# A graph network with an eigensolver on eight cores: the update row of a Householder loop taken from ScalarE's scaled row, the side work of the search divided anew, the tail graph by graph

## The chip, the cores and the metric

The kernel runs on the 8 cores of one Trainium2 chip. Each core computes 16 of the 128 graphs of the batch and, for itself, the whole eigendecomposition that all graphs share. The metric is the time of one execution in device microseconds (us), that of the slowest core. Engines are called PE (TensorE, the matmul engine), DVE (VectorE), ACT (ScalarE), POOL (GpSimd) and SP (SyncE, which issues the transfers).

## The reference

Two pre-normalised residual layers over `x` (128 graphs, 120 nodes, 512 features) and one adjacency matrix `adj` (120 x 120):

```python
h = relu(layernorm(x))
Ln = dinv[:, None] * (diag(degv) - A) * dinv[None, :]      # the same for all graphs
_, U = eigh(Ln)                                            # 120 x 120
out = relu((U^T h) @ W1 + b1) @ W2 + b2
# non-local block on out: softmax(theta^T maxpool(phi)) applied to maxpool(g), then wo, batchnorm
z = bn(wo(...)) + out
x = x + U z + z
h = relu(layernorm(x))
z_l, z_g, v = h @ W_lang^T, h @ W_grav^T, h @ W_V^T
K = w * row_norm(relu(cos(z_l)) * mask) + (1 - w) * row_norm(exp(-dist2(z_g) / 2s^2) * mask)
x = x + (K @ v) @ W_O^T
```

## The kernel before

The program has two blocks.

**The eigensolver.** First a Householder loop of 118 steps (j = 0 to 117, lines 364 to 528) brings the scaled Laplacian to tridiagonal form. Every step works on a row that gets one element shorter: `rest` has 119 - j elements. A step is a cycle over four engines. DVE takes the current row `x` (`row_even` and `row_odd` by turns), forms its square sum (L474), from it the scalar `nbeta` (L493), the column `vcol` (L498), and the reciprocals `pair_inv` (L504). PE multiplies the matrix with the column `xcol` (L259, result `hh_y`) and with `vcol` (L263, `hh_p`), multiplies the collected transformation `qt` (L268, `hh_r`) and copies the matrix into the update's accumulator (L271). DVE forms the dot product `vy` (L508, a multiply with an accumulator read behind it), then the small scalars `cs`, `half`, `vyh`, `nt` and `nh` (L511 to L520). ACT scales `hh_y` to `ys` (named y_scaled in the trace, L372) and the first row of x to `vn_row` (L373). Then DVE writes the next row (L525, waits for `ys` and `nt`) and after it the update row `u` (L528, waits for `nh`). The next row leads to the next step's L474; `u` leads to PE's two rank-one products (L275, L276), to ACT's copy of the matrix (L378), and to the next step's L259. ACT then scales `hh_r` (L382), POOL subtracts it from `qt` (L195), and PE's L268 needs that. Behind L271 stand two, behind L276 three matmuls on zeros (`warm`, L63), whose result nobody reads. All engines work strictly in the order of the program, so the place of a line in a step is the place in its engine's queue.

Then a search finds the 120 eigenvalues by counting negative pivots in three rounds (`for it in range(ROUNDS + 1)`). A round is a recursion of 59 steps on DVE (L655 and L658, twice each), signs (L675), a matmul over them and one over the middle pivots on PE (L305, L309), and then DVE's `total` (L681). `SIDE_OF` gives PE and ACT side work in each of the three rounds, ahead of that round's L305 in PE's queue: products of weights and, per graph, normalisation, transposes (L1107) and the first layer (L1119). DVE has side work of its own between its last sign and L681, in `beside_pairing(it)`: in round 0 two widths and a variance, in round 1 the norm of the batch normalisation and a row of small preparations (L613 to L627), in round 2 the gate scalars (`dve_gate`, L1330 to L1335, six operations each waiting for the one before), one reciprocal (L630), a memset and a copy. In round 0 DVE also waits for the placing matmuls (L314, L318) before L698. POOL's part of the normalisation runs ahead by `SCALED_BY`. The eigenvectors and their signs follow.

**The graphs.** A second block handles the 16 graphs in quads of four, as a pipeline of 16 slots per quad; the first layer (steps 0 to 7 per graph) of one quad runs beside the second layer (pieces with names like L0, GG, V3, KT, O0) of the quad before. DVE's part opens with constants (L1719 to L1724), then the first `xo` (L1735). The last quad's tail: DVE mixes the two kernels per graph (`mix`, L1858), PE runs WARM_LAST matmuls on zeros and transposes the four results into one bank (L1583, piece KT), ACT copies them in one instruction (L1670), PE multiplies with the values (L1588, pieces O0 to O3), DVE adds the residual (L1874) and SP stores.

Of the kernel before, what the change touches and what calls it, by code (L numbers as in the profile page):

```python
# [7 lines left out]
ACT = mybir.ActivationFunctionType  # L8
# [9 lines left out]
P = 128  # L18
# [33 lines left out]
WARM_SOLVES, WARM_SIGNS, WARM_TAIL, WARM_END, WARM_LAST = 76, 12, 18, 6, 12  # L52
# [13 lines left out]
def eigensolver(nc, outer, ctx, adj, keep, front, prep):  # L66
# [11 lines left out]
    def bank(name, own):  # L78
# [18 lines left out]
             "vy", "nt", "ys", "p", "nh", "u", "vcn", "r", "vyh", "qm", "qt", "upd", "mat", "first", "begin"]  # L97
# [3 lines left out]
        "vy", "vyh", "nt", "nh", "vcn")}  # L101
# [49 lines left out]
    with ExitStack() as own:  # L151
# [204 lines left out]
        def _(act):  # L356
# [49 lines left out]
        def _(dve):  # L406
# [59 lines left out]
            for j in range(STEPS):  # L466
# [60 lines left out]
                dve.wait_ge(hh["nh"], n)  # L527
                V.scalar_tensor_tensor(u_row[:, rest], x[0:1, rest], c["nh"][0:1, 0:1], ps_p[0:1, rest],  # L528
# [75 lines left out]
            def beside_pairing(it):  # L604
# [6 lines left out]
                elif it == 1:  # L611
# [12 lines left out]
                    for side, dd in ((0, 0), (1, 1)):  # L624
                        also(V.tensor_tensor(row(2 + side), at(diag_row, dd), edge, ALU.subtract))
# [1328 lines left out]
```

## Time and profile before

| what | value |
|---|---|
| runs, us | 827.48, 827.76 (median), 840.75 |
| profiled execution, us | 826.76 |
| its span on the slowest core, us | 824.4 |
| spans of the eight cores, us | 816.9 to 824.5 |
| granted TensorE clock, mean of the span per core | 0.958 to 0.964 |
| busy share of the span | PE 89%, PEld 64%, DVE 79%, ACT 41%, POOL 24% |
| Householder loop | 8.8 to about 334 us, its first eight steps to 34 us |
| search, vectors and signs | to 486 us |
| graphs | to 824.5 us |

The span runs from the first to the last instruction of one core; the execution's time adds what lies around it (2.4 us here). Start times below count from the span's start. PEld is the loading of weights, which overlaps PE. A busy share is an average over stages with different limits and tells nothing of which wait ends last. DVE's durations overlap: an instruction may start before the one ahead of it has ended, if it doesn't need its result.

### The profile page before, as it was taken

The page shows a single profiled execution, that of the slowest core. Times are in us where ns is not written, and L with a number is a line of the kernel's source. Part 1 is how long each engine was busy: PE and PEld are TensorE (multiplying, and loading weights), DVE is VectorE, ACT ScalarE, POOL GpSimd, SP SyncE. Part 2 cuts the span into 40 slices and gives each one's busy share as a digit, 9 for nine tenths or more (in the row PEclk, how much of TensorE's full clock was granted, in tenths as well). Part 3 has the DMA queues.
Part 4 walks back from the last instruction along what each step waited for, and adds up shares of the span by engine and source line. Part 5 has one row for each costly group of instructions (what it writes and reads, how often), then busy time and mean ns, then how long its engine had stood idle before and what let it go on. Part 6 is the DMA issues. An engine that isn't in the chain of part 4 may idle for free. (4 is left out here: it accounts for less than half of the span.)

```text
span 824.4 us, 15536 instructions; the slowest of 8 cores (816.9 to 824.5 us)
## 1 busy us (share of the span) xinstructions
PE 736.1 (89%) x3968; PEld 523.6 (64%) x3968; DVE 648.7 (79%) x4407; ACT 336.9 (41%) x1066; POOL 201.5 (24%) x709
## 2 busy tenths in 40 slices
PE   8999999999999999767587588899999999999897
PEld 5766666666677777455444355567757766776484
DVE  7899999999999999998999866653775477546524
ACT  3444544444444444472825003433343334433221
POOL 3455555555444444321300000000000000000000
PEclk9999999999999999888878699999999999999999
DMA  8500000000000000010300030000003001200101
GB/s 174 123 2 2 2 2 2 2 2 2 2 2 2 2 2 2 1 51 1 103 1 0 1 81 15 1 1 0 1 1 96 1 0 37 60 1 0 49 1 48
DMA packets 11218, 18.05 MB, mean 22 GB/s; under 512 B 2441, under 2 KB 3075, under 8 KB 11131
## 3 DMA queue, kind: packets, MB, share of 16 engines
q1 hardware_dynamic: 11131, 17.07, 8.1%
q8 instruction: 32, 0.52, 0.3%
q14 instruction: 55, 0.45, 0.2%
HBM read 13.14 MB, written 3.93 MB: 21 GB/s over the span
## 5 line engine op out<-in xcount | busy, mean ns | idle before, releaser
L63 PE MATMUL hh_warm<-idle 128*128 128x256 bf16 x682 | 122.9, 289 | 0.0
L63 PEld LDWEIGHTS hh_warm<-idle 128*128 128x128 bf16 x682 | 60.7, 103 | 19.2 <-issue 1.3
L372 ACT ACTIVATE y_scaled<-hh_y,off_and_ab_inv 120x119 f32<-120x119 f32 (+58 forms) x118 | 36.8, 312 | 74.5 <-DVE junk_y L508 74.5
L658 DVE SCALAR_TENSOR_TENSOR pivot_table<-q_inv,fold_noff,pivot_table 120x12 f32<-120x12 f32 (+1 forms) x354 | 64.5, 224 | 0.0
L1432 POOL TENSOR_TENSOR rs<-ve,half_power 120x1 f32<-120x1 f32 x16 | 8.8, 548 | 221.5 <-DVE ve L1774 221.5
L275 PE MATMUL hh_matrix<-u_row,vn_row 1*120 1x120 f32 x236 | 56.6, 320 | 6.9 <-DVE u_row L528 3.8
L364 ACT ACTIVATE hh_c_norm<-hh_c_s,half_power 120x1 f32<-120x1 f32 x118 | 34.8, 295 | 61.6 <-DVE junk L474 61.6
L655 DVE RECIPROCAL q_inv<-pivot_table 120x12 f32<-120x12 f32 (+1 forms) x354 | 59.6, 209 | 0.1
L275 PEld LDWEIGHTS hh_matrix<-u_row,vn_row 1*120 1x120 f32 x236 | 34.3, 183 | 38.0 <-DVE u_row L528 38.0
L195 POOL TENSOR_TENSOR qt<-qt,q_add 120x120 f32<-120x120 f32 x118 | 53.1, 450 | 14.9 <-ACT q_add L382 8.4
L259 PE MATMUL hh_y<-mat_a,hh_c_xcol 120*120 120x120 f32 x236 | 56.2, 321 | 0.4 <-POOL hh_c_xcol L203 0.4
L259 PEld LDWEIGHTS hh_y<-mat_a,hh_c_xcol 120*120 120x120 f32 x236 | 35.1, 188 | 18.5 <-ACT mat_a L378 10.5
L271 PE MATMUL hh_matrix<-mat_a,ident 120*120 120x120 f32 x236 | 45.7, 276 | 0.0
L276 PE MATMUL hh_matrix<-vn_row,u_row 1*120 1x120 f32 x236 | 44.8, 270 | 0.0
L378 ACT ACTIVATE mat_a<-hh_matrix 120x118 f32<-120x118 f32 (+58 forms) x118 | 26.0, 221 | 41.7 <-PE hh_matrix L276 41.7
L1119 PE MATMUL lap_s<-w,front_ht 128*120 128x128 f32 x128 | 24.3, 350 | 20.1 <-ACT y_all L1073 19.7
L382 ACT ACTIVATE q_add<-hh_r,hh_c_vcn 120x120 f32<-120x120 f32 x118 | 42.0, 356 | 0.0
L1638 ACT ACTIVATE prob<-bank,nmax 128x256 f32<-128x256 f32 x64 | 29.5, 473 | 23.3 <-DVE nmax L1746 23.3
L1670 ACT ACTIVATE z_t<-bank 128x480 f32<-128x480 f32 x32 | 18.0, 576 | 48.7 <-PE bank L1552 24.1
L1119 PEld LDWEIGHTS lap_s<-w,front_ht 128*120 128x120 f32 x128 | 21.0, 244 | 23.6 <-issue 23.0
L271 PEld LDWEIGHTS hh_matrix<-mat_a,ident 120*120 120x120 f32 x236 | 35.6, 192 | 0.0
L276 PEld LDWEIGHTS hh_matrix<-vn_row,u_row 1*120 1x120 f32 x236 | 35.1, 187 | 0.0
(489 smaller groups left out, 2072.3 us busy)
## 6 DMA issues: line engine op xcount, KB each, us to landing
front_x<-in_x SPq DMA_DIRECT2D x1, 3840.0 KB, 23.6
x<-in_x SPq DMA_DIRECT2D x16, 240.0 KB, 4.9
out<-x SPq DMA_DIRECT2D x16, 240.0 KB, 2.8
raw<-in_L_gnn_W_lang SPq DMA_DIRECT2D x1, 1024.0 KB, 6.1
raw<-in_L_gnn_W_grav SPq DMA_DIRECT2D x1, 1024.0 KB, 5.2
raw<-in_L_gnn_W_O SPq DMA_DIRECT2D x1, 1024.0 KB, 5.5
raw<-in_L_gnn_W_V SPq DMA_DIRECT2D x1, 1024.0 KB, 9.5
w<-in_L_gnn_W SPq DMA_DIRECT2D x2, 256.0 KB, 24.0
```

The source lines that it names most:

```text
L63: nc.tensor.matmul(bank[:, 0:WARM_COLUMNS], idle[:, 0:P], idle[:, 0:WARM_COLUMNS], start=True, stop=True)
L195: G.tensor_tensor(qt[:, :], qt[:, :], q_add[:, :], ALU.subtract).then_inc(hh["qt"], 1)
L259: nc.tensor.matmul(ps_y[0:N, 0:N], c["xcol"][:, 0:1].to_broadcast([N, N]), mat[:, 0:N], start=True, stop=True).then_inc(hh["y"], 1)
L271: nc.tensor.matmul(ps_m[0:N, 0:N], ident[0:N, 0:N], mat[:, 0:N], start=True, stop=False)
L275: nc.tensor.matmul(ps_m[0:N, 0:N], vn_row[:, :], u_row[:, 0:N], start=False, stop=False)
L276: nc.tensor.matmul(ps_m[0:N, 0:N], u_row[:, :], vn_row[:, 0:N], start=False, stop=True).then_inc(hh["upd"], 1)
L364: A(c["norm"][:, :], c["s2"][:, :], ACT.Sqrt, bias=keep.half_power[0:N, 4:5]).then_inc(hh["norm"], 1)
L372: A(ys[:, rest], ps_y[0:N, rest], ACT.Copy, scale=pair_inv[:, 0:1]).then_inc(hh["ys"], 1)
L382: A(q_add[:, :], ps_r[0:N, 0:N], ACT.Copy, scale=c["vcn"][:, 0:1]).then_inc(hh["qm"], 1)
L655: V.reciprocal(qinv[g][:, 0:per], table[:, i - 1, part[g]]).then_inc(s_inv[g], 1)
L658: V.scalar_tensor_tensor(table[:, i, part[g]], qinv[g][:, 0:per], fold_e2[:, i - 1:i], table[:, i, part[g]], ALU.mult, ALU.add).then_inc(s ...
L1119: last = nc.tensor.matmul(front.yb[0:N, 0:HID], htf[g % 2][:, c, :], w1[:, c, :], start=(c == 0), stop=(c == DC - 1))
```

## The change

Loop: `u` is formed from ACT's `vn_row` instead of x, ahead of the next row; ACT scales `vn_row` ahead of `ys`, as soon as `pair_inv` and POOL's `v0` are there; the factor 0.5 goes into L508's product, `half` becomes a scaling of `nbeta` that stands ahead of the dot product, `vyh` is gone, and `nh` stands ahead of `nt`. Search: the rounds get 5, 6 and 5 graphs instead of 6, 6 and 4; DVE's preparations of round 1 go to round 0, the `edge` part of them behind the ranking's scalars, where DVE waits for the placing matmuls; the gate scalars go to the opening of the second block. Tail: 4 matmuls on zeros instead of 12, transposes wait for their own graph's mix and go to banks of their own, ACT copies graph by graph, and each product waits for its own copy. The core of the diff:

```diff
-SIDE_OF = [[("weight", 0)] + [("graph", g) for g in range(0, 6)],
-           [("weight", 1)] + [("graph", g) for g in range(6, 12)],
-           [("weight", 2), ("weight", 3), ("weight", 4)] + [("graph", g) for g in range(12, B)]]
+SIDE_OF = [[("weight", 0)] + [("graph", g) for g in range(0, 5)],
+           [("weight", 1)] + [("graph", g) for g in range(5, 11)],
+           [("weight", 2), ("weight", 3), ("weight", 4)] + [("graph", g) for g in range(11, B)]]
-SCALED_BY = [5 + LEAD, 11 + LEAD, B]
+SCALED_BY = [4 + LEAD, 10 + LEAD, B]
...
-WARM_SOLVES, WARM_SIGNS, WARM_TAIL, WARM_END, WARM_LAST = 76, 12, 18, 6, 12
+WARM_SOLVES, WARM_SIGNS, WARM_TAIL, WARM_END, WARM_LAST = 76, 12, 18, 6, 3
...
+                act.wait_ge(hh["rcp"], n)
+                act.wait_ge(hh["v0"], n)
+                A(vn_row[:, rest], rowx[j % 2][0:1, rest], ACT.Copy, scale=pair_inv[0:1, 1:2]).then_inc(hh["vn"], 1)
                 act.wait_ge(hh["vy"], n)
                 A(ys[:, rest], ps_y[0:N, rest], ACT.Copy, scale=pair_inv[:, 0:1]).then_inc(hh["ys"], 1)
-                A(vn_row[:, rest], rowx[j % 2][0:1, rest], ACT.Copy, scale=pair_inv[0:1, 1:2]).then_inc(hh["vn"], 1)
...
                 V.reciprocal(pair_inv[:, :], pivot_pair[:, :, j]).then_inc(hh["rcp"], 1)
 
+                V.tensor_scalar(c["half"][:, :], c["nbeta"][:, :], 0.5, None, ALU.mult)
+
                 dve.wait_ge(hh["y"], n)
                 dve.wait_ge(hh["v0"], n)
-                V.scalar_tensor_tensor(junk_y[:, rest], ps_y[0:N, rest], 1.0, x[:, rest], ALU.mult, ALU.mult,
+                V.scalar_tensor_tensor(junk_y[:, rest], ps_y[0:N, rest], 0.5, x[:, rest], ALU.mult, ALU.mult,
                                        accum_out=c["vy"][:, :]).then_inc(hh["vy"], 1)
                 dve.wait_ge(hh["rcp"], n)
-                V.tensor_tensor(c["cs"][:, :], pair_inv[:, 1:2], pair_inv[:, 0:1], ALU.mult).then_inc(hh["cs"], 1)
-                V.scalar_tensor_tensor(c["half"][:, :], pair_inv[:, 1:2], 0.5, c["nbeta"][:, :], ALU.mult, ALU.mult)
+                V.scalar_tensor_tensor(c["cs"][:, :], pair_inv[:, 1:2], 2.0, pair_inv[:, 0:1], ALU.mult, ALU.mult)\
+                    .then_inc(hh["cs"], 1)
+
                 dve.wait_ge(hh["vy"], n)
-                V.scalar_tensor_tensor(c["vyh"][:, :], c["vy"][:, :], 0.5, pair_inv[:, 1:2], ALU.mult, ALU.mult).then_inc(hh["vyh"], 1)
+                dve.wait_ge(hh["p"], n)
+                V.scalar_tensor_tensor(c["nh"][:, :], ps_p[0:N, j + 1:j + 2], c["half"][:, 0:1], c["vy"][:, :],
+                                       ALU.mult, ALU.add).then_inc(hh["nh"], 1)
                 dve.wait_ge(hh["cs"], n)
                 V.tensor_tensor(c["nt"][:, :], c["vy"][:, :], c["cs"][:, :], ALU.mult).then_inc(hh["nt"], 1)
 
-                dve.wait_ge(hh["vyh"], n)
-                dve.wait_ge(hh["p"], n)
-                V.scalar_tensor_tensor(c["nh"][:, :], ps_p[0:N, j + 1:j + 2], c["half"][:, 0:1], c["vyh"][:, :],
-                                       ALU.mult, ALU.add).then_inc(hh["nh"], 1)
-
+                dve.wait_ge(hh["nh"], n)
+                dve.wait_ge(hh["vn"], n)
+                V.scalar_tensor_tensor(u_row[:, rest], vn_row[:, rest], c["nh"][0:1, 0:1], ps_p[0:1, rest],
+                                       ALU.mult, ALU.subtract).then_inc(hh["u"], 1)
                 dve.wait_ge(hh["ys"], n)
                 dve.wait_ge(hh["nt"], n)
                 V.scalar_tensor_tensor(nxt[:, rest], x[:, rest], c["nt"][:, 0:1], ys[:, rest],
                                        ALU.mult, ALU.subtract).then_inc(hh["x"], 1)
-                dve.wait_ge(hh["nh"], n)
-                V.scalar_tensor_tensor(u_row[:, rest], x[0:1, rest], c["nh"][0:1, 0:1], ps_p[0:1, rest],
-                                       ALU.mult, ALU.subtract).then_inc(hh["u"], 1)
...
                     prep.dve_variance(dve)
-                elif it == 1:
-                    prep.dve_norm(dve)
                     also(V.tensor_copy(noff_in[:, 0:HALF_N], noff_row[:, 0:HALF_N]))
...
-                    also(V.tensor_scalar(edge_sign, at(noff_row, 0), 0.0, -0.5, ALU.is_le, ALU.add))
...
+                elif it == 1:
+                    prep.dve_norm(dve)
                 elif it == 2:
-                    prep.dve_gate(dve)
                     also(V.reciprocal(after_zero[:, :], after_zero[:, :]))
...
+            def beside_ranks():
+
+                also(V.tensor_scalar(edge_sign, at(noff_row, 0), 0.0, -0.5, ALU.is_le, ALU.add))
...
                     dve.wait_ge(s_ranked, 1)
+                    beside_ranks()
                     dve.wait_ge(s_placed, 1)
...
                             warm_products(nc, keep.idle, bA, WARM_LAST)
+                            nc.tensor.matmul(bA[:, 0:WARM_COLUMNS], keep.idle[:, 0:P], keep.idle[:, 0:WARM_COLUMNS],
+                                             start=True, stop=True).then_inc(full[bank.of(p)], 1)
+                            for i in range(QUAD):
+                                pe.wait_ge(M["mix"], q + 1 + i)
+                                nc.tensor.transpose(pb[1 + i][0:N, 0:N], ta[:, i, :], ident[0:N, 0:N])                                    .then_inc(M["turned"], 1)
+                            return
...
-                        if k == 0:
+                        if t == QUADS + 1:
+                            pe.wait_ge(M["kept"], k + 1)
+                        elif k == 0:
                             bank.wait_taken(pe, "KT", t)
...
+                    if p == "KT" and t == QUADS + 1:
+                        A(last_tick[:, :], keep.half_power[0:N, 0:1], ACT.Copy).then_inc(free[bank.of(p)], 1)
+                        for i in range(QUAD):
+                            act.wait_ge(M["turned"], i + 1)
+                            A(kt[:, i, :], pb[1 + i][0:N, 0:N], ACT.Copy).then_inc(M["kept"], 1)
                         return
...
                     V.memset(tick[:, 1 + r:2 + r], 0.0).then_inc(free[r], 1)
+                prep.dve_gate(dve)
...
-                        ins.then_inc(M["mix"], 1)
+                            if t == QUADS or i == QUAD - 1:
+                                ins.then_inc(M["mix"], 1)
```

The two prints below and those after them show an engine's queue, one row per instruction: line, operation, result and operands, shape. DVE in the loop's step with 53 elements, from the second element of `pivot_pair` (named off_and_ab) on, before:

```order
L504 RECIPROCAL off_and_ab_inv<-off_and_ab 120x2
L508 SCALAR_TENSOR_TENSOR junk_y,hh_c_vy<-hh_y,row_even 120x53
L511 TENSOR_TENSOR hh_c_cs<-off_and_ab_inv 120x1
L512 SCALAR_TENSOR_TENSOR hh_c_half<-off_and_ab_inv,hh_c_nbeta 120x1
L514 SCALAR_TENSOR_TENSOR hh_c_vyh<-hh_c_vy,off_and_ab_inv 120x1
L516 TENSOR_TENSOR hh_c_nt<-hh_c_vy,hh_c_cs 120x1
L520 SCALAR_TENSOR_TENSOR hh_c_nh<-hh_p,hh_c_half,hh_c_vyh 120x1
L525 SCALAR_TENSOR_TENSOR row_odd<-row_even,hh_c_nt,y_scaled 120x53
L528 SCALAR_TENSOR_TENSOR u_row<-row_even,hh_c_nh,hh_p 1x53
L474 SCALAR_TENSOR_TENSOR junk,hh_c_s<-row_odd 120x52
```

and after:

```order
L506 RECIPROCAL off_and_ab_inv<-off_and_ab 120x2
L508 TENSOR_SCALAR hh_c_half<-hh_c_nbeta 120x1
L512 SCALAR_TENSOR_TENSOR junk_y,hh_c_vy<-hh_y,row_even 120x53
L515 SCALAR_TENSOR_TENSOR hh_c_cs<-off_and_ab_inv 120x1
L520 SCALAR_TENSOR_TENSOR hh_c_nh<-hh_p,hh_c_half,hh_c_vy 120x1
L523 TENSOR_TENSOR hh_c_nt<-hh_c_vy,hh_c_cs 120x1
L527 SCALAR_TENSOR_TENSOR u_row<-vn_row,hh_c_nh,hh_p 1x53
L531 SCALAR_TENSOR_TENSOR row_odd<-row_even,hh_c_nt,y_scaled 120x53
L476 SCALAR_TENSOR_TENSOR junk,hh_c_s<-row_odd 120x52
```

`half` now stands between the reciprocal and the dot product, `vyh` is gone, `nh` has passed `nt`, and `u` has passed the next row; the step has one DVE instruction less.

PE where the search's first round ends (lap_t, lap_d and lap_s are the side work's banks, hh_matrix and hh_warm take the signs and the middle pivots), before:

```order
L1107 MATMUL lap_t<-ident,front_h 128x120 x4
L1119 MATMUL lap_s<-w,front_ht 120x128 x4
L1107 MATMUL lap_d<-ident,front_h 128x120 x4
L1119 MATMUL lap_s<-w,front_ht 120x128 x4
L1107 MATMUL lap_t<-ident,front_h 128x120 x4
L1119 MATMUL lap_s<-w,front_ht 120x128 x4
L305 MATMUL hh_matrix<-negative_pivots,pair_bf 120x480 x2
L309 MATMUL hh_warm<-middle_pivot,pair 120x16
```

and after:

```order
L1111 MATMUL lap_t<-ident,front_h 128x120 x4
L1123 MATMUL lap_s<-w,front_ht 120x128 x4
L1111 MATMUL lap_d<-ident,front_h 128x120 x4
L1123 MATMUL lap_s<-w,front_ht 120x128 x4
L305 MATMUL hh_matrix<-negative_pivots,pair_bf 120x480 x2
L309 MATMUL hh_warm<-middle_pivot,pair 120x16
```

One graph (its transposes and its product) has gone from in front of the signs; it stands in the second round now, and one of that round in the third.

DVE at the opening of the second block, before:

```order
L1719 TENSOR_SCALAR minus_two_ident<-ident 128x128
L1721 MEMSET xo 121x512 x2
L1724 MEMSET tick 120x1 x3
L1735 TENSOR_TENSOR xo<-bank,b_all 120x512
L1738 TENSOR_REDUCE phi<-bank 128x256
```

and after:

```order
L1738 TENSOR_SCALAR minus_two_ident<-ident 128x128
L1740 MEMSET xo 121x512 x2
L1743 MEMSET tick 120x1 x3
L1334 TENSOR_SCALAR gate<-gate 128x1
L1335 RECIPROCAL gate<-gate 128x1
L1336 TENSOR_SCALAR gate<-gate 128x1
L1337 TENSOR_TENSOR gate<-gate 128x1
L1338 TENSOR_SCALAR gate<-gate 128x1
L1339 RECIPROCAL gate<-gate 128x1
L1755 TENSOR_TENSOR xo<-bank,b_all 120x512
```

The six chained gate operations stand in front of the first `xo`.

## Rows read from the trace of the kernel before

**Rows 1.** Timeline, DVE, ACT and PEld, loop's step with 53 elements (start us, us, engine, line, operation).

```profile
200.21 0.20 DVE L474 SCALAR_TENSOR_TENSOR junk<-row_even 120x53 f32<-120x53 f32 x1
...
201.77 0.17 DVE L504 RECIPROCAL off_and_ab_inv<-off_and_ab 120x2 f32<-120x2 f32 x1
201.85 0.21 DVE L508 SCALAR_TENSOR_TENSOR junk_y<-hh_y,row_even 120x53 f32<-120x53 f32 x1
...
202.11 0.30 ACT L372 ACTIVATE y_scaled<-hh_y,off_and_ab_inv 120x53 f32<-120x53 f32 x1 [0.60 <-DVE junk_y L508]
...
202.32 0.22 DVE L520 SCALAR_TENSOR_TENSOR hh_c_nh<-hh_p,hh_c_half,hh_c_vyh 120x1 f32<-120x1 f32 x1
...
202.47 0.28 DVE L525 SCALAR_TENSOR_TENSOR row_odd<-row_even,hh_c_nt,y_scaled 120x53 f32<-120x53 f32 x1
...
202.66 0.25 DVE L528 SCALAR_TENSOR_TENSOR u_row<-row_even,hh_c_nh,hh_p 1x53 f32<-1x53 f32 x1
...
202.84 0.19 DVE L474 SCALAR_TENSOR_TENSOR junk<-row_odd 120x52 f32<-120x52 f32 x1
202.96 0.28 PEld L275 LDWEIGHTS hh_matrix<-u_row,vn_row 1*120 1x120 f32 x2 [0.26 <-DVE u_row L528]
```

**Rows 2.** Timeline, DVE and ACT, the step with 108 elements.

```profile
49.12 0.27 DVE L508 SCALAR_TENSOR_TENSOR junk_y<-hh_y,row_odd 120x108 f32<-120x108 f32 x1
...
49.44 0.35 ACT L372 ACTIVATE y_scaled<-hh_y,off_and_ab_inv 120x108 f32<-120x108 f32 x1 [0.69 <-DVE junk_y L508]
...
49.82 0.33 DVE L525 SCALAR_TENSOR_TENSOR row_even<-row_odd,hh_c_nt,y_scaled 120x108 f32<-120x108 f32 x1
...
50.30 0.25 DVE L474 SCALAR_TENSOR_TENSOR junk<-row_even 120x107 f32<-120x107 f32 x1
```

**Rows 3.** Timeline, DVE and PE, the step with 11 elements.

```profile
311.37 0.23 DVE L525 SCALAR_TENSOR_TENSOR row_odd<-row_even,hh_c_nt,y_scaled 120x11 f32<-120x11 f32 x1
...
311.51 0.21 DVE L528 SCALAR_TENSOR_TENSOR u_row<-row_even,hh_c_nh,hh_p 1x11 f32<-1x11 f32 x1
...
311.65 0.15 DVE L474 SCALAR_TENSOR_TENSOR junk<-row_odd 120x10 f32<-120x10 f32 x1
...
311.86 0.46 PE L275 MATMUL hh_matrix<-u_row,vn_row 1*120 1x120 f32 x2
```

**Rows 4.** Timeline, DVE, an early step.

```profile
22.40 0.28 DVE L508 SCALAR_TENSOR_TENSOR junk_y<-hh_y,row_odd 120x116 f32<-120x116 f32 x1 [0.83 <-PE hh_y L259]
```

**Rows 5.** Windows, busy us (instructions): PE, PEld, DVE, ACT, POOL, granted clock, DMA share, GB/s.

```profile
200.00:336.00 136.00, 132.08 (x897) 96.75 (x894) 131.31 (x1311) 64.12 (x264) 63.57 (x260) 1.00 0.01 2
```

**Rows 6.** Timeline, search, first round's end: PE's last two graphs and DVE's total.

```profile
371.59 1.11 PE L1119 MATMUL lap_s<-w,front_ht 128*120 128x128 f32 x8 [0.62 <-ACT y_all L1073]
...
375.01 1.10 PE L1119 MATMUL lap_s<-w,front_ht 128*120 128x128 f32 x8 [1.90 <-ACT y_all L1073]
...
376.75 0.17 DVE L681 TENSOR_SCALAR total<-hh_warm 120x16 f32<-120x16 f32 x1 [2.88 <-PE hh_warm L309]
```

**Rows 7.** Timeline, search, end of the second and third round.

```profile
418.02 0.45 PE L309 MATMUL hh_warm<-middle_pivot,pair 120*120 120x24 f32 x2
...
419.57 0.17 DVE L681 TENSOR_SCALAR total<-hh_warm 120x24 f32<-120x24 f32 x1
...
457.43 1.27 PE L305 MATMUL hh_matrix<-negative_pivots,pair_bf 120*120 120x480 bf16 x3 [2.77 <-DVE negative_pivots L675]
...
458.22 0.15 DVE L1330 TENSOR_SCALAR gate<-gate 128x1 f32<-128x1 f32 x1
...
459.37 0.90 DVE L630 RECIPROCAL after_zero<-after_zero 120x120 f32<-120x120 f32 x1
```

**Rows 8.** Timeline, opening of the second block, DVE.

```profile
488.97 0.69 DVE L1735 TENSOR_TENSOR xo<-bank,b_all 120x512 f32<-120x512 f32 x1 [0.61 <-PE bank L1470]
```

**Rows 9.** Timeline, tail, PE.

```profile
814.41 1.48 PE L63 MATMUL bank<-idle 128*128 128x256 bf16 x12 [0.69 <-ACT v L1670]
...
817.02 3.67 PE L1588 MATMUL bank<-v,kt 120*120 120x512 f32 x8 [0.71 <-issue]
```

More of the change, by code:

```diff
@@ L96, in eigensolver @@
     names = ["x", "sq", "xsum", "xcol", "sign", "norm", "s2sign", "nsign", "nbeta", "v0", "vcol", "off", "rcp", "cs", "vn", "y",
-             "vy", "nt", "ys", "p", "nh", "u", "vcn", "r", "vyh", "qm", "qt", "upd", "mat", "first", "begin"]
+             "vy", "nt", "ys", "p", "nh", "u", "vcn", "r", "qm", "qt", "upd", "mat", "first", "begin"]
     hh = {n: sem("hh_" + n) for n in names}
@@ L100, in eigensolver @@
         "s2", "xsum", "xcol", "alpha", "sign", "mask", "norm", "inv", "s2sign", "s2m", "turn", "nsign", "nbeta", "cs", "half",
-        "vy", "vyh", "nt", "nh", "vcn")}
+        "vy", "nt", "nh", "vcn")}
     vcols = [sb("v_column_even", [N, 1]), sb("v_column_odd", [N, 1])]
@@ L620, in beside_pairing @@
                     also(V.memset(wide_coef[:, 0:1], 0.0))
-                    also(V.tensor_scalar(edge_sign, at(noff_row, 0), 0.0, -0.5, ALU.is_le, ALU.add))
-                    link_tri(V.scalar_tensor_tensor(edge, at(noff_row, 0), -1.0, at(noff_row, 0), ALU.mult, ALU.max))
-                    also(V.tensor_scalar(edge_sign, edge_sign, 2.0, None, ALU.mult))
-                    for side, dd in ((0, 0), (1, 1)):
-                        also(V.tensor_tensor(row(2 + side), at(diag_row, dd), edge, ALU.subtract))
-                    for side, ee in ((0, -1), (1, 1)):
-                        also(V.tensor_tensor(row(4 + side), edge, at(noff_row, ee), ALU.mult))
+                elif it == 1:
+                    prep.dve_norm(dve)
                 elif it == 2:
-                    prep.dve_gate(dve)
                     also(V.reciprocal(after_zero[:, :], after_zero[:, :]))
@@ L633, in beside_pairing @@
                     also(V.tensor_copy(table[:, last_half, 0:WIDEST], ends_raw[:, :]))
+            def beside_ranks():
+                also(V.tensor_scalar(edge_sign, at(noff_row, 0), 0.0, -0.5, ALU.is_le, ALU.add))
+                link_tri(V.scalar_tensor_tensor(edge, at(noff_row, 0), -1.0, at(noff_row, 0), ALU.mult, ALU.max))
+                also(V.tensor_scalar(edge_sign, edge_sign, 2.0, None, ALU.mult))
+                for side, dd in ((0, 0), (1, 1)):
+                    also(V.tensor_tensor(row(2 + side), at(diag_row, dd), edge, ALU.subtract))
+                for side, ee in ((0, -1), (1, 1)):
+                    also(V.tensor_tensor(row(4 + side), edge, at(noff_row, ee), ALU.mult))
             for it in range(ROUNDS + 1):
@@ L1359, in build @@
         ta, tc = sb("work_a", [N, QUAD, N]), sb("work_c", [N, QUAD, N])
-        kt = sb("kt", [N, QUAD, N])
+        kt, last_tick = sb("kt", [N, QUAD, N]), sb("last_tick", [N, 1])
         sm = sb("small", [N, 16, QUAD])
@@ L1366, in build @@
         M = {n: sem("b_" + n) for n in (
+            "turned", "kept",
             "h", "sq_l", "diag_l", "diag_g", "dist", "exp", "mix", "pow", "chain", "ones", "high")}
@@ L1649, in layer2 @@
                     if p[0] in "OX" or p in ("RL", "RG"):
+                        return
+                    if p == "KT" and t == QUADS + 1:
[3 more added lines that the diff above has]
+                            A(kt[:, i, :], pb[1 + i][0:N, 0:N], ACT.Copy).then_inc(M["kept"], 1)
                         return
```

## The prediction

> **What bounds the kernel now.** I read in this order: the page's busy shares, the window of the loop, one loop step in three lengths, then the ends of the search's rounds, the opening and the tail. The loop takes some 325 of 824 us, and in its window PE is busy for 132.08 and DVE for 131.31 of 136 us at a granted clock of 1.00 [rows 5]. So shares don't say which engine sets the step; a step's own rows must.
>
> In the step with 53 elements [rows 1] the next L474 starts 2.63 us after this one. L504 starts at 1.56, L508 at 1.64, and no idle time is marked ahead of L508, though it also waits for PE's `hh_y`. So `hh_y` is there in time, and the step is closed by DVE's own chain: row, reciprocals, dot product, next row. In an early step it is otherwise: DVE stood 0.83 us ahead of L508 until PE had ended [rows 4]. That holds for the first eight steps. In the short steps PE starts L275 only at 311.86, though `u` ended at 311.72 [rows 3]: there PE's queue has begun to press too. The reader is to see two cycles of nearly one length. One goes from the row to the next row on DVE and ACT; the other goes from `u` over PE and ACT back to L508. The change shortens the second and touches the first.
>
> **The loop, step with 53 elements** [rows 1]. Up to L504 nothing changes. Then:
> - `half` now stands ahead of the dot product. Nothing hides it, since DVE has no idle time there. L508 follows L504 at a distance of 0.08; I take 0.08 for this slot.
> - The sum `vy` is usable 0.26 us after L508's start (ACT, which waits for it, starts at 202.11). `nh` runs then: 0.22, and `u`, which needs it, can start 0.05 later (the same handover as from row 311.37 + 0.23 to 311.65 [rows 3]). So `u` starts 0.53 after L508, where it was 0.81. It is earlier by 0.28, less the 0.08.
> - The next row stands behind `u` now. `u` holds DVE for 0.18 (202.66 to 202.84). The row starts 0.71 after L508, where it was 0.62.
> - L474 needs the row's end: 0.28 + 0.05. Before it came 0.37 behind the row's start, as `u` lay between. This gives back 0.04.
>
> L508 to L474 was 0.99 and becomes 0.26 + 0.22 + 0.05 + 0.18 + 0.28 + 0.05 = 1.04; with `half` the step is longer by 0.13.
>
> The step with 108 elements [rows 2]: 1.18 from L508 to L474 becomes 0.32 + 0.22 + 0.05 + 0.24 + 0.33 + 0.05 = 1.21 (0.24 is half the distance from row to L474); with `half` +0.11. In the short steps some of it falls into a wait for PE; between 0 and 0.13 I take 0.05.
>
> The new waits. ACT's `vn_row` waits for the reciprocals and `v0`; behind it queue `ys` and the next root. The row needs `ys` at 0.26 + 0.30 + 0.06 = 0.62 (the last term is 202.47 less the end of L372), and starts at 0.71, so 0.09 of slack takes up what ACT loses. `nh` now waits directly for `hh_p`, with `vyh` no longer between (L508 to L520 was 0.47); no row bounds its arrival from below, so I cost it at 0 and keep +0.05 per step for the range. PE, POOL's `qt` and the matmuls on zeros get more time per step, not less.
>
> The early eight steps stay as PE sets them. As the slots are rounded up, I take 0.10 for 80 steps and 0.05 for 30: **+9.5 us**. Ends: if `half` and the later row cost nothing, 0; at 0.13 and late `hh_p`, +14.
>
> A rule that speaks for the opposite: the Trainium skill, "VectorE: DVE Perf Modes", "Rules for kernel authors", says that DVE's chains are shortened by fewer operations, since each one empties the pipe before the next. The step has one operation less. Row 202.47 lasts 0.28 and the next starts 0.19 later, so here independent operations overlap and the rule does not hold as written.
>
> **The search.** Round one: DVE was idle for 2.88 until 376.75, behind PE's last graph; one graph takes 375.01 - 371.59 = 3.42 [rows 6]. With it gone DVE's own work ends the wait: idle began at 373.87, and seven small operations more, some 0.5, make 374.4. I take **-2.25** (ends -1.9 and -2.8). The edge work lies in DVE's wait for the placing matmuls: 0 to +0.2, I take +0.1. Round two: DVE is rid of all but the norm; the pairing product is there at 418.02 + 0.45 + 0.05 = 418.5, total started at 419.57: **-1.05** [rows 7]. Round three: the gate is 459.37 - 458.22 = 1.15. But PE gets one graph more. Its idle time ahead of the signs was 2.77; DVE comes 1.05 sooner, which leaves 1.7 for a graph of 3.1 to 3.4. PE is then late by 1.4 or more, and of the 1.15 I count **-0.4** (ends 0 and -1.15).
>
> **The opening.** The gate's 1.15 stands ahead of the first `xo`, with 0.61 of idle time there [rows 8]: **+0.54**. The chain behind `xo` has no slack at the start of a pipeline.
>
> **The tail** [rows 9]. Twelve matmuls on zeros take 1.48, so four end at 814.90 where twelve ended at 815.89. From there to L1588 it was 1.13, with four transposes and a copy of 480 columns. Now one transpose and a copy of 120 columns suffice (ACT's copies of 53 and 108 columns took 0.30 and 0.35 [rows 1, 2]), some 0.6 with handovers. L1588 starts at 815.5 instead of 817.02: **-1.5** (at least -1.0, if the 1.13 stays).
>
> **The sum.** 826.76 + 9.5 - 2.25 + 0.1 - 1.05 - 0.4 + 0.54 - 1.5 = 831.7, for the profiled execution, which lies 1.0 below the median of the runs; for the median 832.7.
>
> **The rivals.**
> - *The loop stays as it is.* The slot of `half` is swallowed in the distance that L508 keeps from L504 anyway, and the row loses nothing to `u`. For: 0.08 is the resolution at which such slots are read. Against: no idle time in front of L508. 832.7 - 9.5 = 823.2.
> - *The loop gets shorter.* The way from `u` over PE back to L508 is the bound after all, or one DVE operation less counts in full. For: the early and short steps [rows 3, 4], and `u` leaves 0.2 sooner. Against: the middle step. At 0.08 per step for 110 steps -9: 814. The rule above would give just this.
> - *PE's clock falls in the loop.* Each step leaves PE 0.1 us more of idle time. Rows show 1.00 granted with PE busy for 97% [rows 5]. Were a tenth of the loop, 32 us, granted 1.2 instead of 2.4 GHz, PE's work there would take up to twice as long: some +16 to +30, so 849 to 863, slower than before. It decides from a mean granted clock of about 0.95 in the loop. For it: nothing in the loop's rows. The Trainium skill, "TensorE: Matmul & The Clock Gate", Part 1, says that the low clock is the array's default and that activity lifts it, and so speaks for watching this.
> - *The side work doesn't do what it says.* The third round waits longer for PE's extra graph than the first two gain: +3, 836.
>
> **How the numbers follow.** Forecast 0.60 (own range 828 to 838); loop unchanged 0.20; loop shorter 0.11; clock 0.05; side work 0.04. The range 820 to 838 holds the forecast and the unchanged loop and leaves out most of the shorter loop and the clock. Two per cent, about what a measurement of this kernel can tell from no change, is 16.6 us: faster than 811 needs more than the shorter loop's 814, chance 0.03; slower than 844 needs the clock, 0.05; within, 0.92.
>
> **What would show each step.** Right: the step with 53 elements lasts 2.72 to 2.77; the next row starts 0.7 behind the dot product; PE's L275 has idle time ahead of it or starts at once after its warm matmuls; no idle time ahead of L508. Total in round one starts without a wait of more than 0.3; PE's signs in round three have no idle time ahead of them, DVE's total does. The first `xo` starts without idle time; the first L1588 starts 1.1 us after the first matmul on zeros instead of 2.6. Wrong: a step of 2.6 or less, idle time ahead of L508 as in rows 4, or a granted clock under 0.97 in the loop.

## The result and the profile after

The change makes the kernel slower: 857.9 us, the median of four runs, against 827.7 for the kernel before on the same chip. The ratio is 1.038, with a 95% interval from 1.033 to 1.044. The prediction said 832.7 with a range of 820 to 838. Its sign for the forecast case (+0.6%) was right; the size was not, and the chance of 0.92 for "within two per cent" stood on the wrong side.

Spans and mean granted clocks of TensorE in the changed kernel's profiled execution, for the slowest core and the two dies:

```profile
core 4: 853.1 us, clock 0.964
...
die 0 (median of its cores): 849.2 us, clock 0.968
die 1 (median of its cores): 852.5 us, clock 0.962
```

The median span of the eight cores is 851.0 us, where it was 822.1. The first question is which stage has the loss. The loop's first and last square (L474 before, L476 now) start at 8.8 and 332.1 us in the profile of before and at 8.9 and 365.2 in this one: 323.3 us have become 356.3, **+33.0**. What lies outside the loop went from 824.5 - 323.3 = 501.2 to 853.1 - 356.3 = 496.8 us, **-4.4**. The prediction had +9.5 and -4.56. These are the slowest cores, core 6 before and core 4 after; by the medians of the eight cores the loop went from 321.0 to 356.2 us, +35.2, and the rest lost 7.2. Either way it is the loop's term that failed, and the rest of the sum can be left alone for now.

In some of the experiments below a ratio's interval is wide, because most runs on their chip had cores at a lower granted clock; there the spans of the cores with a mean clock of 0.955 or more (called "at full clock") are compared, which over all runs are 816 to 826 us for the kernel before and 847 to 854 for the change, with medians of 821.5 and 850.5.

The loop's window, to be held against [rows 5] (the same columns):

```profile
200.00:369.00 169.00, 157.43 (x991) 109.37 (x989) 161.58 (x1396) 71.73 (x293) 67.35 (x289) 1.00 0.01 2
```

The granted clock is 1.00, as before; the rival "PE's clock falls in the loop", whose 849 to 863 us would fit the measured time, is refuted by this one number. DVE is still busy for 96% of the window. It doesn't wait more, it is *busy* for longer, so the next view is the list of DVE's groups. In it stands a group whose mean has more than doubled (the last columns: busy us, mean ns, idle us before them):

```profile
L502 DVE SCALAR_TENSOR_TENSOR off_and_ab<-hh_c_alpha,hh_c_nbeta,hh_c_s2m 120x1 f32<-120x1 f32 x118 | 53.7, 455 | 0.0
```

L502 computes alpha times nbeta plus s2m, one element in each partition. The same instruction is L500 in the kernel before. Here are its durations there, as ns min/median/max:

```profile
L500 DVE SCALAR_TENSOR_TENSOR off_and_ab<-hh_c_alpha,hh_c_nbeta,hh_c_s2m x118: 206/207/219, 10.2 to 333.3; 120x1 f32<-120x1 f32 x118
```

118 times 207 ns is 24.4 us, and 53.7 less that is **29.3 us**, nearly the whole loss (of the 118, 110 are long, and the other eight take their old time). No view of waits shows it: the instruction has begun, so its time is called busy. Only a duration that can't be that of one element tells that it is held. What is it held by? The timeline of one step of the changed kernel, DVE, ACT and POOL:

```profile
219.51 0.17 DVE L506 RECIPROCAL off_and_ab_inv<-off_and_ab 120x2 f32<-120x2 f32 x1
219.60 0.13 DVE L508 TENSOR_SCALAR hh_c_half<-hh_c_nbeta 120x1 f32<-120x1 f32 x1
219.65 0.20 DVE L512 SCALAR_TENSOR_TENSOR junk_y<-hh_y,row_even 120x53 f32<-120x53 f32 x1
...
219.71 0.34 ACT L373 ACTIVATE vn_row<-row_even,off_and_ab_inv 1x53 f32<-1x53 f32 x1 [1.03 <-DVE off_and_ab_inv L506]
...
219.89 0.22 DVE L520 SCALAR_TENSOR_TENSOR hh_c_nh<-hh_p,hh_c_half,hh_c_vy 120x1 f32<-120x1 f32 x1
...
219.96 0.28 ACT L375 ACTIVATE y_scaled<-hh_y,off_and_ab_inv 120x53 f32<-120x53 f32 x1
...
220.16 0.26 DVE L527 SCALAR_TENSOR_TENSOR u_row<-vn_row,hh_c_nh,hh_p 1x53 f32<-1x53 f32 x1
220.35 0.26 DVE L531 SCALAR_TENSOR_TENSOR row_odd<-row_even,hh_c_nt,y_scaled 120x53 f32<-120x53 f32 x1
...
220.64 0.21 DVE L476 SCALAR_TENSOR_TENSOR junk<-row_odd 120x52 f32<-120x52 f32 x1
...
221.30 0.36 ACT L384 ACTIVATE q_add<-hh_r,hh_c_vcn 120x120 f32<-120x120 f32 x1
...
221.79 0.19 POOL L207 TENSOR_TENSOR row_odd<-hh_c_alpha,hh_c_nbeta 120x1 f32<-120x1 f32 x1 [0.52 <-DVE hh_c_nbeta L495]
221.91 0.47 DVE L502 SCALAR_TENSOR_TENSOR off_and_ab<-hh_c_alpha,hh_c_nbeta,hh_c_s2m 120x1 f32<-120x1 f32 x1
221.93 0.44 POOL L195 TENSOR_TENSOR qt<-qt,q_add 120x120 f32<-120x120 f32 x1
...
222.49 0.17 DVE L506 RECIPROCAL off_and_ab_inv<-off_and_ab 120x2 f32<-120x2 f32 x1
```

The step lasts 2.98 us (219.51 to 222.49); it was 2.63 [rows 1]. The reader is to see the last pair. POOL's subtraction L195 starts 0.02 behind L502, and both end together, at 222.37 and 222.38. The subtraction reads two tiles of SBUF, and so does L502 (alpha and s2m; nbeta comes in as its scalar operand, from SBUF too). In the kernel before the same pair stood like this:

```profile
201.16 0.35 ACT L382 ACTIVATE q_add<-hh_r,hh_c_vcn 120x120 f32<-120x120 f32 x1
...
201.33 0.19 POOL L207 TENSOR_TENSOR row_even<-hh_c_alpha,hh_c_nbeta 120x1 f32<-120x1 f32 x1 [0.52 <-DVE hh_c_nbeta L493]
201.46 0.21 DVE L500 SCALAR_TENSOR_TENSOR off_and_ab<-hh_c_alpha,hh_c_nbeta,hh_c_s2m 120x1 f32<-120x1 f32 x1
...
201.59 0.15 DVE L502 TENSOR_TENSOR off_and_ab<-hh_c_turn,hh_c_nbeta 120x1 f32<-120x1 f32 x1
201.59 0.45 POOL L195 TENSOR_TENSOR qt<-qt,q_add 120x120 f32<-120x120 f32 x1
```

There `q_add` ended at 201.51, just after POOL had started L207, and L195 could only start at 201.59, 0.13 behind L500. Now `u` leaves earlier against the rest of the step, `q_add` ends at 221.66, well before L207, and L195 follows L207 at once. A tenth of a microsecond on POOL, an engine that nobody waited for, goes with 0.27 more on the engine that sets the step.

An early step still waits for PE, by less than in [rows 4]:

```profile
22.34 0.28 DVE L512 SCALAR_TENSOR_TENSOR junk_y<-hh_y,row_odd 120x116 f32<-120x116 f32 x1 [0.63 <-PE hh_y L259]
```

The search answers to [rows 6, 7] with these rows (total of round one, signs and total of round two, signs, reciprocal and total of round three), the opening to [rows 8] with the last:

```profile
407.68 0.17 DVE L684 TENSOR_SCALAR total<-hh_warm 120x16 f32<-120x16 f32 x1
...
447.66 1.51 PE L305 MATMUL hh_matrix<-negative_pivots,pair_bf 120*120 120x480 bf16 x3 [2.78 <-DVE negative_pivots L678]
...
449.52 0.18 DVE L684 TENSOR_SCALAR total<-hh_warm 120x24 f32<-120x24 f32 x1
...
487.40 1.27 PE L305 MATMUL hh_matrix<-negative_pivots,pair_bf 120*120 120x480 bf16 x3 [0.32 <-DVE negative_pivots L678]
...
489.17 0.17 DVE L684 TENSOR_SCALAR total<-hh_warm 120x24 f32<-120x24 f32 x1
...
518.80 0.69 DVE L1755 TENSOR_TENSOR xo<-bank,b_all 120x512 f32<-120x512 f32 x1 [0.59 <-PE bank L1475]
```

And the tail, to [rows 9]:

```profile
844.57 0.50 PE L63 MATMUL bank<-idle 128*128 128x256 bf16 x3 [0.69 <-ACT v L1689]
...
845.32 0.76 ACT L1668 ACTIVATE kt<-bank 120x120 f32<-120x120 f32 x4 [0.72 <-PE bank L1590]
...
845.69 3.66 PE L1601 MATMUL bank<-v,kt 120*120 120x512 f32 x8
```

### The profile page after: what moved, and what is told of

Read it like the earlier page. It is cut to its first block and busy times, and to the rows that moved or that the text cites. A ratio compares the mean times of both kernels' runs of the same rounds, so it can differ in the third digit from the quotient of the medians.

```text
span 853.1 us, 15642 instructions; the slowest of 8 cores (848.0 to 853.1 us)
## 1 busy us (share of the span) xinstructions
PE 750.7 (88%) x3960; PEld 522.0 (61%) x3960; DVE 680.2 (80%) x4289; ACT 334.2 (39%) x1070; POOL 179.2 (21%) x709
## 5 line engine op out<-in xcount | busy, mean ns | idle before, releaser
L502 DVE SCALAR_TENSOR_TENSOR off_and_ab<-hh_c_alpha,hh_c_nbeta,hh_c_s2m 120x1 f32<-120x1 f32 x118 | 53.7, 455 | 0.0
L195 POOL TENSOR_TENSOR qt<-qt,q_add 120x120 f32<-120x120 f32 x118 | 51.8, 439 | 3.9 <-ACT q_add L384 3.8
L373 ACT ACTIVATE vn_row<-row_even,off_and_ab_inv 1x119 f32<-1x119 f32 (+58 forms) x59 | 20.4, 346 | 59.3 <-DVE off_and_ab_inv L506 59.3
L373 ACT ACTIVATE vn_row<-row_odd,off_and_ab_inv 1x118 f32<-1x118 f32 (+58 forms) x59 | 20.3, 345 | 58.0 <-DVE off_and_ab_inv L506 57.9
L1651 ACT ACTIVATE prob<-bank,nmax 128x256 f32<-128x256 f32 x64 | 29.5, 473 | 23.3 <-DVE nmax L1766 23.3
L375 ACT ACTIVATE y_scaled<-hh_y,off_and_ab_inv 120x119 f32<-120x119 f32 (+58 forms) x118 | 34.0, 289 | 2.3 <-DVE junk_y L512 2.2
## 6 DMA issues: line engine op xcount, KB each, us to landing
front_x<-in_x SPq DMA_DIRECT2D x1, 3840.0 KB, 24.4
```

What stands on the lines that cost most here:

```text
L195: G.tensor_tensor(qt[:, :], qt[:, :], q_add[:, :], ALU.subtract).then_inc(hh["qt"], 1)
L502: V.scalar_tensor_tensor(ab, c["alpha"][:, :], c["nbeta"][:, 0:1], c["s2m"][:, :], ALU.mult, ALU.add)
```

## The experiments

**Theory A**: while POOL's subtraction works, a DVE instruction with two inputs in SBUF is held until it ends; the change moved the subtraction onto such an instruction. **Rivals**: L502 is held by something else in the new step (a value that comes late, the new order of ACT); or the loss is spread over the loop's chain, as the prediction's sum had it.

**1. POOL's subtraction later.** Nothing but the order on POOL:

```
-                if j:
-                    turn_q(j - 1)
                 pool.wait_ge(hh["vcol"], n)
+                if j:
+                    turn_q(j - 1)
```

> The change, with one wait moved: POOL waits for vcol ahead of its subtraction from qt, so this starts some 0.1 us later. Theory A (in the change L502, which reads two tiles from SBUF, is held up by POOL's subtraction, which now starts beside it): L502 goes back from a mean of 455 ns to about 210, the step with 53 elements from 2.98 to 2.70 to 2.76, the run to 829 to 833. Theory B (L502 is long for a reason of its own, or the new order alone makes the loop long): L502 stays at 450 or more and the run at 855 or more.

Measured 829.06 us, ratio 1.0026 [1.0009, 1.0044]. The column that POOL waits for is made by L500, so the subtraction starts behind it, and L502 has a head start (timeline):

```profile
210.01 0.21 DVE L502 SCALAR_TENSOR_TENSOR off_and_ab<-hh_c_alpha,hh_c_nbeta,hh_c_s2m 120x1 f32<-120x1 f32 x1
...
210.16 0.44 POOL L195 TENSOR_TENSOR qt<-qt,q_add 120x120 f32<-120x120 f32 x1
```

Against the change that is 1.0382 - 1.0026 = 0.0356 of 827.7, or 29.5 us, give or take some 5 by the two intervals; it agrees with the 29.3 that L502 had too much. In the two profiles the loop's median over the eight cores goes from 356.2 to 328.2 us, 28.0 less. The start of one POOL instruction carries the surprise. It doesn't yet say what holds L502.

**2. Half a subtraction.** `q_add` and `qt` are subtracted over 60 of 120 columns; the other half of `qt` is left as it was.

```
-G.tensor_tensor(qt[:, :], qt[:, :], q_add[:, :], ALU.subtract).then_inc(hh["qt"], 1)
+G.tensor_tensor(qt[:, 0:60], qt[:, 0:60], q_add[:, 0:60], ALU.subtract).then_inc(hh["qt"], 1)
```

> The change, with POOL's subtraction over 60 of its 120 columns; so half of the update of qt is left out. Theory A: L502 ends with POOL's subtraction, which takes 220 to 290 ns now; L502 lasts 230 to 300 ns, the run 833 to 842. Theory B: L502 does not depend on the length of POOL's work, 450 ns and 855 or more.

Durations of both instructions (ns min/median/max):

```profile
L195 POOL TENSOR_TENSOR qt<-qt,q_add x118: 308/310/391, 14.2 to 354.6; 120x60 f32<-120x60 f32 x118
...
L502 DVE SCALAR_TENSOR_TENSOR off_and_ab<-hh_c_alpha,hh_c_nbeta,hh_c_s2m x118: 206/345/349, 10.4 to 352.0; 120x1 f32<-120x1 f32 x118
```

The kernel's slowest core is core 3. On that core POOL's instruction went from 436 to 310 ns (median), by 126, and L502 from 471 to 345, by 126 too. I had expected 230 to 300 for L502 since I took half the columns for half the time. That was wrong, but the two fell by the same amount. The single run took 854.9 us; its six cores at full clock had spans of 833.2 to 839.7. L502 waits for the *end* of the subtraction.

**3. Both of DVE's second inputs in PSUM.** This is the experiment that tells a contention over reads of SBUF from a value that comes late. s2m and turn are written to PSUM and read from there, so that L502 and L504 read one tile of SBUF each; POOL's order and start stay.

```
-V.tensor_scalar(c["turn"][:, :], c["mask"][:, :], -2.0, 1.0, ALU.mult, ALU.add)
-V.scalar_tensor_tensor(c["s2m"][:, :], c["mask"][:, :], HUGE, c["s2"][:, :], ALU.mult, ALU.add)
+V.tensor_scalar(ps_d[0:N, 504:505], c["mask"][:, :], -2.0, 1.0, ALU.mult, ALU.add)
+V.scalar_tensor_tensor(ps_d[0:N, 500:501], c["mask"][:, :], HUGE, c["s2"][:, :], ALU.mult, ALU.add)
```

L502 and L504 read the same two columns.

> The change with two scalars of the loop, s2m and turn, kept in PSUM instead of SBUF, so that L502 (alpha and s2m) and L504 (turn and nbeta) read one SBUF tile each; POOL's order and the start of its subtraction stay. If DVE waits because an instruction of its own with two SBUF inputs and POOL's subtraction want the same port, L502 takes 205 to 235 ns though the subtraction runs beside it, the step is about 2.70 us and the time 828 to 834 us. If any DVE instruction is held while POOL works on 120x120, or if L502 waits for a value, L502 stays near 470 ns and the time at 856 to 862 us.

The timeline has the same collision as the change, and it costs nothing:

```profile
209.85 0.20 DVE L502 SCALAR_TENSOR_TENSOR off_and_ab<-hh_c_alpha,hh_c_nbeta,lap_d 120x1 f32<-120x1 f32 x1
209.87 0.44 POOL L195 TENSOR_TENSOR qt<-qt,q_add 120x120 f32<-120x120 f32 x1
209.98 0.15 DVE L504 TENSOR_TENSOR off_and_ab<-lap_d,hh_c_nbeta 120x1 f32<-120x1 f32 x1
210.16 0.17 DVE L506 RECIPROCAL off_and_ab_inv<-off_and_ab 120x2 f32<-120x2 f32 x1
```

L502 again stands 0.02 ahead of L195 and takes 200/203/215 ns. Its scalar operand nbeta still comes from SBUF, so by this run it is the two tensor inputs that count. The ratio, 1.013 [0.993, 1.034], is too wide to say more; the cores at full clock have spans of 820.2 to 826.8, some 27 to 29 below the change.

**4. Only s2m in PSUM.** The edit is the second line of the pair above, alone.

> Only s2m in PSUM, turn stays in SBUF. By the port, L502 (one SBUF input now) takes 205 to 235 ns and L504 behind it, with two SBUF inputs, is held in its place until POOL's subtraction ends: L504 380 to 430 ns instead of 147, and the time stays at 852 to 860 us. If PSUM frees the step for another reason (a value that comes earlier), L504 stays at 147 ns and the time is 828 to 834 us.

```profile
213.09 0.20 DVE L502 SCALAR_TENSOR_TENSOR off_and_ab<-hh_c_alpha,hh_c_nbeta,lap_d 120x1 f32<-120x1 f32 x1
213.11 0.44 POOL L195 TENSOR_TENSOR qt<-qt,q_add 120x120 f32<-120x120 f32 x1
213.22 0.34 DVE L504 TENSOR_TENSOR off_and_ab<-hh_c_turn,hh_c_nbeta 120x1 f32<-120x1 f32 x1
```

L502 is free and L504 behind it, whose two inputs are still in SBUF, is held until 213.56; the subtraction ends at 213.55. Its median is 346 ns where I had expected 380 to 430: it is issued 0.11 behind POOL's start, and only what is left of the 0.44 holds it. The single run took 861.95 us; its cores at full clock had 840.3 to 847.0, some 20 above experiment 3, and so most of the loss of the change. Whichever is the first DVE instruction with two SBUF inputs to meet the subtraction pays.

**5. The next row ahead of `u`.** The change, with L531 issued ahead of L527, as in the kernel before.

> The change, with the next row (L531) issued ahead of `u` (L527), as before had it; nothing else is moved, POOL's order stays. If POOL's subtraction is what holds L502, `u` some 0.3 us later brings the matrix copy and `q_add` some 0.3 us later, so that the subtraction starts behind L502's start, as in before: L502 back to about 207 ns in most steps, and the time 829 to 836 us. A few steps may still meet it, L504 then instead of L502. If the long L502 comes from anything else in the new step, it stays at 470 ns and the time stays at 857 to 862 us.

Ratio 1.0049 [1.0015, 1.0083], or 831.8 us. L502 is at 206/207/479 ns on core 5: `u` leaves later, so does `q_add`, and L195 starts 0.13 behind L502 again (208.88 and 208.75 in a middle step). On each core a single L502 of 118 was held, for 0.48, the only one with L195 0.03 or less behind it; from 0.06 on none was. Two to six L504 per core were held in its place, as I had expected of a few. So it isn't ScalarE's scaled row that costs 29 us, but the moment at which it lets `u` go.

**6. The wait and the row ahead of `u`.**

> The change with POOL's subtraction behind the wait for the column, and the next row (L531) ahead of `u` (L527). If the row is bound by ScalarE's `ys` (it started 0.12 us behind the end of `ys` and 0.18 behind `u`), taking `u` from in front of it gives back at most 0.07 us a step, and the square behind it then stands behind `u` again: 821 to 829 us, most likely the 828 to 829 us of the kernel that has the wait alone. If `u`'s 0.18 us in front of the row is the whole of what the new loop still costs, 820 to 822 us.

Ratio 1.0056 [1.0002, 1.0109], or 832.3 us, above the range that I gave. In a middle step the row came only 0.04 sooner (0.80 behind the reciprocal instead of 0.84, ScalarE's `ys` in front of it), and the square stood 0.37 behind the row instead of 0.29, since `u` lay between them. With this ACT order the row's place behind `u` costs nothing; I had put 0.18 a step on it as an upper bound.

**7. Half's slot.** The change with `half` (L508) between off and the reciprocal.

```
                 V.tensor_tensor(off, c["turn"][:, :], c["nbeta"][:, :], ALU.mult).then_inc(hh["off"], 1)
+                V.tensor_scalar(c["half"][:, :], c["nbeta"][:, :], 0.5, None, ALU.mult)
                 dve.wait_ge(hh["off"], n)
                 V.reciprocal(pair_inv[:, :], pivot_pair[:, :, j]).then_inc(hh["rcp"], 1)
-                V.tensor_scalar(c["half"][:, :], c["nbeta"][:, :], 0.5, None, ALU.mult)
```

> The change, with the scaling of nbeta to half put between the pivot (L504) and its reciprocal, where DVE waits for its own result. If its slot ahead of the dot product costs what the prediction said (0.05 to 0.08 per step) the run is 5 to 9 us shorter, 848 to 852, with L512 following the reciprocal at 0.08 instead of 0.14. If it was swallowed, 855 to 858.

Ratio 1.0418 [1.0353, 1.0484]: no gain. The cores at full clock have spans of 847.6 to 854.4, as in the change. The timeline shows why (`u` is L526 here):

```profile
220.14 0.17 DVE L507 RECIPROCAL off_and_ab_inv<-off_and_ab 120x2 f32<-120x2 f32 x1
220.22 0.21 DVE L511 SCALAR_TENSOR_TENSOR junk_y<-hh_y,row_odd 120x52 f32<-120x52 f32 x1
...
220.34 0.34 ACT L373 ACTIVATE vn_row<-row_odd,off_and_ab_inv 1x52 f32<-1x52 f32 x1 [1.03 <-DVE off_and_ab_inv L507]
...
220.79 0.26 DVE L526 SCALAR_TENSOR_TENSOR u_row<-vn_row,hh_c_nh,hh_p 1x52 f32<-1x52 f32 x1
```

The dot product now stands 0.08 behind the reciprocal instead of 0.14, and `u` stands 0.65 behind it in both. What `u` waits for is ScalarE's `vn_row`: 0.20 from the reciprocal, 0.34 long, 0.11 of handover. The other value that it needs, `nh`, is ready sooner here:

```profile
220.48 0.22 DVE L519 SCALAR_TENSOR_TENSOR hh_c_nh<-hh_p,hh_c_half,hh_c_vy 120x1 f32<-120x1 f32 x1
```

It ends at 220.70, 0.09 ahead of `u`, where 0.05 was between them in the change; the 0.04 won on `nh` doesn't reach `u`. `half` is hidden behind `vn_row`.

**8. The same beside the wait.**

> The kernel that has the wait alone, with half between off (L504) and the reciprocal (L506), so that nothing but the dot product stands behind the reciprocal. If half's slot between reciprocal and dot product were on the path, 0.05 us in 118 steps: 823 us. If `u` and the row are bound by ScalarE's two products, nothing is gained and the reciprocal comes 0.06 us later: 829 to 836 us.

Ratio 1.0145 [1.0028, 1.0261], a wide interval with its centre at 839.7 us, above the 829 to 836 that I gave; the cores at full clock have spans of 819.5 to 827.3, where the wait alone had 819.6 to 826.9 and one of 832.1. No gain here either, and no sharper statement than that.

**9. The loop alone, added and removed.** First before with only the change's loop, then the change with before's loop, then the latter with POOL's wait.

> Before with only the loop of the change (ScalarE's order, `u` from the scaled row and ahead of the next row, half on its own). If the loop carries the whole loss and the rest of the change gives 5 us by itself, 860 to 864 us, and L502 at about 470 ns. If search and tail have a part in the loss, 850 us or less.

> The loop of before with the change's search, opening and tail. By the prediction's terms outside the loop (-2.25, +0.1, -1.05, -0.4, +0.54, -1.5) it is 4.6 us faster than before: 823. If the side work or the opening cost more than read, between 825 and 828.

> The change with the loop of before, and POOL's subtraction behind the wait for the column. L500 takes 207 ns in the loop of before already, so there is nothing to free: if the wait only acts through the held instruction, 822 to 823 us as without it. If waiting is worth something by itself, 818 us or less; if it makes the second product late, 825 us or more.

The loop alone: ratio 1.0378 [1.0319, 1.0437], or 859.0 us, with L502 at 471 to 473 ns (median), the whole loss; the centre is just below the 860 to 864 that I gave. Its cores at full clock have 855.6 to 858.0, with a median some 6 above that of the change, which is what the rest of the change gives back. All but the loop: ratio 0.9936 [0.9918, 0.9955], or 822.4 us, **faster than both kernels**, by 0.6% against the one before. With the wait in that one nothing more is won: its ratio is wide, 0.991 [0.974, 1.008], and the two runs with all cores at full clock took 821.9 and 822.0.

## Why the prediction was wrong

**The bound.** "The step is closed by DVE's own chain" was right against the other candidate, PE: DVE is busy for 161.58 of 169 us in the slow loop too, and with the hold gone the step lasts 2.70 us (207.62 to 210.32, from reciprocal to reciprocal in experiment 1), near the 2.72 to 2.77 of the prediction. But the chain is DVE's and ACT's together: `u` waits for `vn_row` (experiment 7).

**The step that failed** stands in two sentences: "Up to L504 nothing changes" and "PE, POOL's `qt` and the matmuls on zeros get more time per step, not less". I asked of POOL only whether it would be late. It would be *early*, and what it then ran beside was an instruction of the very stretch that I had declared unchanged. The rows for it lay in the trace: L195 started 0.13 behind L500 and 0.08 behind `q_add`'s end, and my own sum let `u` go 0.2 sooner. A hold itself was there too, on the instruction behind L500 in the kernel before (ns min/median/max):

```profile
L502 DVE TENSOR_TENSOR off_and_ab<-hh_c_turn,hh_c_nbeta x118: 145/147/401, 10.3 to 333.4; 120x1 f32<-120x1 f32 x118
```

The line is L504 in the change. In one step of 118 (up to five on other cores) it started 0.05 behind L195 and took 0.40 instead of 0.15. A term of +28 to +29.5 us is missing from the sum.

The Trainium skill has the rule, under "SBUF — State Buffer", "Who interferes with whom": a DVE instruction with two SBUF inputs contends with a GpSimd instruction that reads SBUF, and the loser is blocked for the whole of the other. The runs agree with it in each part (203 ns with one input in PSUM, 346 for the next instruction with two inputs, 126 ns less for a subtraction 126 shorter). The same page of the Trainium skill also says that whoever issues first gets the port (the way into SBUF that the two engines share). In these records L502 starts 0.02 *ahead* of L195 and is still the one that is held; the measured edge lies between 0.03 and 0.06 of head start, and it is the measured edge that a schedule has to keep. Whether a recorded start is the moment of issue no run here shows. From the rows of before alone, with L195 at 0.45 us, a hold of up to 0.45 could have been priced as a rival.

**The chain's term, +9.5.** Right in kind, somewhat too large. The wait alone against before's loop is 1.0026 - 0.9936 = 0.0090, or 7.4 us; by the loop's medians in the profiles it is 328.2 - 321.0 = 7.2, and with the 28.0 of the hold this makes up the 35.2. In the step with 53 elements the reciprocal to the next square was 1.07 [rows 1] and is 1.13, +0.06 where I had +0.13. From reciprocal to dot product it is 0.14 (I took 0.16), to the row 0.70 (0.71), from there to the square 0.29 (0.33). So the lengths were good, and each came out a little too long. But the reason given for the start of `u`, the chain dot product and `nh`, was wrong by experiment 7: it is `vn_row`. My check of ACT's new order asked only for `ys`.

**Search, round one.** -2.25 and +0.1 for the edge work: on the slowest cores total came 42.4 us behind the loop's last square, where it was 44.6; -2.2. No wait is left ahead of it. Five other cores had waited 4.67 us there and not 2.88, and they won 4.0. **Round two,** -1.05: from total to total 41.84 instead of 419.57 - 376.75 = 42.82 [rows 6, 7], -0.98. **Round three,** -0.4: 489.17 - 449.52 = 39.65 instead of 460.35 - 419.57 = 40.78, so -1.13, the gate's whole 1.15. PE was not late: it still waits 0.32 for DVE's signs, where it waited 2.77 [rows 7] and where I had it late by 1.4; only on cores 0 and 2 did DVE wait for PE, 0.30 and 0.42. This term was mis-sized, within its ends.

**The opening,** +0.54: on five of the eight cores the idle time ahead of the first `xo` went from 0.61 to 0.03, as forecast, and it starts 29.1 to 29.3 behind the last total instead of 28.6, +0.5 to +0.7. On the slowest core it is 29.6, +1.0, and 0.59 of idle time is there, behind a product of PE; why PE is later there stays open. **The tail,** -1.5: L1601 starts 1.12 behind the first matmul on zeros (844.57 to 845.69), as forecast, where it was 2.61 [rows 9]. From the last mix to the last product's start 5.4 us became 3.9, -1.5. Together these terms gave -4.4 on the slowest cores and 822.4 by experiment, for -4.56 and 823.2. That they meet so closely is in part luck: round three gave 0.7 more and the slowest core's opening 0.5 less than forecast, and the median core won 7.2.

**The rivals.** "The loop gets shorter" did not happen; one operation less bought nothing. "PE's clock falls" is out by the window's 1.00, though the measured time lies within its 849 to 863; had the clock not been read, it would have looked right. "The loop stays as it is" was half right about `half`'s slot: it is swallowed. The case that came was none of them. The rival on the slow side was built on PE, the engine with rows that said nothing was wrong; the engine that hurt was the one that I had called relieved.

## What to carry to other kernels

When a change lets something go earlier, ask of each instruction that starts sooner what it will now run beside, above all a long GpSimd instruction beside short DVE ones with two SBUF inputs on the critical engine. Look at durations, not only at waits: a held instruction counts as busy, and a one-element instruction of 470 ns is the sign. The cure is cheap in either direction: a wait that keeps the long one behind (some 29 us here for moving two lines), or one of the short one's inputs in PSUM.

And build the parts apart: here the part that lost hid one that gained 0.6%.

## What the runs showed of the hardware that was not expected

- The hold has a sharp edge. In the change (core 4) L195 starts 0.02 behind L502's recorded start in 109 of 118 steps and L502 takes 0.47 each time; once it starts 0.03 ahead, for 0.43; in the other eight it starts 0.08 or more behind, and L502 is free. In the kernel before (core 6) the distance is 0.08 or more in all 118, and no L500 is held.
- The edge isn't the same for every DVE instruction. The second element of the pair is a plain TENSOR_TENSOR with both inputs in SBUF. In the kernel before (L502, all eight cores) it is held in each of the 18 steps in which it starts 34 to 54 ns behind L195, and never where it starts 33 ns behind or less, or ahead; in experiment 1 L195 starts 0.02 behind L504 and holds nothing.
- It works the other way too. In the kernel before (core 6) POOL's one-element L201 takes 0.41 to 0.60 us where its recorded start is 23 to 87 ns *ahead* of that of DVE's square over two SBUF inputs, and 0.19 to 0.27 where it is 21 ns ahead or less, or behind. In the change it starts 0.04 behind the square and its median is 0.23. Nobody waits for it there: in both kernels POOL's next instruction, L203, starts 0.09 behind the DVE product that it needs.
- Half the columns of a GpSimd subtraction take 310 of 436 ns, not half.
- Putting one of its inputs in PSUM makes a one-element DVE instruction no slower: 203 ns against 207. Writing that element to PSUM took 156 instead of 149.
